# Row sums of A out of sweep 5's products, and x loaded only transposed

## The diff under test

A's row sums are no longer taken in sweep 0. Before sweep 5, x2's last feature is set to one in the operand (its true value is kept in `x2_last`), sweep 5's products then hold A's row sums in their last feature, and the weight of sweep 5's projection keeps it apart. x is no longer loaded naturally: the product of xT with a pair of weights, 128 columns wide, gives x @ W and centred x side by side; ScalarE copies x out of it and VectorE makes e. The weights are centred ahead of these products, so sweep 1's finishing doesn't centre. xT comes in three parts; two loads of weights become one.

```diff
-W_USER, W_ITEM, W_L1_0, W_L1_1, W_L1_2, W_SELF, W_NEIGH, W_UNIT = range(8)
+W_USER, W_CENTRE, W_ITEM, W_L1_2, W_SELF, W_NEIGH, W_L1_0, W_L1_1, W_UNIT = range(9)
+W_DEGREE = W_USER
+N_CENTRED = 6
+LAST = D - 1
-PROJECT = {0: W_UNIT, 1: W_UNIT, 5: W_UNIT, ...
+PROJECT = {0: W_UNIT, 1: W_UNIT, 5: W_DEGREE, ...
-E_GROUPS = [range(0, 8), range(HALF, HALF + 8), range(8, 16), range(HALF + 8, HALF + 16), range(16, HALF), range(HALF + 16, NT)]
-E_ORDER = [1, 5, 6, 2, 3, 7, 8, 4, 9]
+E_ORDER = [0, 5, 1, 6, 2, 7, 3, 8, 4, 9]
+XT_PARTS = [slice(0, C), slice(C, 3 * C), slice(3 * C, 5 * C)]
...
# loads, SyncE
-            sp.dma_start(w_sb[0:D], weights).then_inc(weights_loaded, 16)
-            sp.dma_start(w_sb[D:P], weights).then_inc(weights_loaded, 16)
-            for h in range(2):
-                sp.dma_start(xT_sb[:, h * HALF * D:(h + 1) * HALF * D], xT[:, h * HALF * D:(h + 1) * HALF * D]).then_inc(xT_loaded[h], 16)
-            for part, rows in x_parts:
-                sp.dma_start(part, x[:, rows, :]).then_inc(x_loaded, 16)
+            sp.dma_start(w_sb[:], weights[:, 0:9, :]).then_inc(weights_loaded, 16)
+            for part, cols in zip(xT_loaded, XT_PARTS):
+                sp.dma_start(xT_sb[:, cols], xT[:, cols]).then_inc(part, 16)
...
-                    if b["before"] in rowsum_of_buf:
-                        sp.wait_ge(rowsums_done, rowsum_of_buf[b["before"]] + 1)
-                elif b["slot"] in X_SLOTS:
-                    sp.wait_ge(x_copied, 2)
...
# ScalarE
+            for g, c in enumerate(E_ORDER):
+                act.wait_ge(dense_done, g + 1)
+                x_at = 0 if c * TC >= USERS // P else 1
+                nc.scalar.copy(feat[X_BUF][:, c * TC:(c + 1) * TC, :], dense_banks[g][:, :, x_at, :]).then_inc(x_copied, 1)
+            act.dma_start(w_sb[:, W_DEGREE, :], weights[:, 9, :]).then_inc(degree_loaded, 16)
...
-                    nc.scalar.activation(turned_sb[t % 2][:, r, :], tr[r % 2][:], ACT.Copy,
-                                         accum_out=rowsum[:, turns[t]["J"], tile:tile + 1]).then_inc(turn_row_copied, 1)
+                    nc.scalar.copy(turned_sb[t % 2][:, r, :], tr[r % 2][:]).then_inc(turn_row_copied, 1)
...
# TensorE ahead of step 0
-            for q in range(HALF):
...
-                    last = nc.tensor.matmul(dense_banks[g][:, q % 8 * D:q % 8 * D + D], xT_sb[part, q * P:(q + 1) * P],
-                                            w_sb[part, w, :], start=True, stop=True)
+            pe.wait_ge(weights_centred, 1)
+            for g in range(NC // 2):
+                if g in (0, 1, 3):
+                    pe.wait_ge(xT_loaded[(g + 1) // 2], 16)
+                if g >= 3:
+                    pe.wait_ge(e_ready, 2 * (g - 3) + 2)
+                for q in range(TC):
+                    for h in range(2):
+                        part = slice(h * D, h * D + D)
+                        first = W_USER if (h * NC // 2 + g) * TC < USERS // P else W_CENTRE
+                        last = nc.tensor.matmul(dense_banks[2 * g + h][:, q, :, :], xT_sb[part, (g * TC + q) * P:(g * TC + q + 1) * P],
+                                                w_sb[part, first:first + 2, :].rearrange("p w d -> p (w d)"), start=True, stop=True)
...
# VectorE, finishing (the degrees stand behind copy_sums in spread)
+                if degrees is not None:
+                    row_sums, dst = degrees
+                    link(V.tensor_scalar(dst, row_sums, 1.0, None, ALU.add))
+                    link(V.reciprocal(dst, dst))
...
-            def sum_rows(st):
...
-                V.tensor_reduce(rowsum[:, st["I"], st["J"] * TC:(st["J"] + 1) * TC], slot_sb[b["slot"]][:], AX.X, ALU.add).then_inc(rowsums_done, 1)
...
# sweep 4
+                    if n == s * NC:
+                        V.memset(feat[OPERAND[s + 1]][:, :, LAST], 1.0)
...
-                    last = normed(dst)
+                    link(V.scalar_tensor_tensor(x2_last[:, rows], h1[:, :, LAST], float(D) ** 0.5, r4[:], ALU.mult, ALU.mult))
+                    last = V.scalar_tensor_tensor(dst[:, :, 0:LAST], h1[:, :, 0:LAST], float(D) ** 0.5,
+                                                  r4[:].unsqueeze(2).to_broadcast([P, TC, LAST]), ALU.mult, ALU.mult)
...
# sweep 5
-                    link(V.tensor_scalar(h2[:], x2, 0.9, 1.0, ALU.mult, ALU.add))
+                    link(V.tensor_scalar(h2[:, :, 0:LAST], x2[:, :, 0:LAST], 0.9, 1.0, ALU.mult, ALU.add))
+                    link(V.tensor_scalar(h2[:, :, LAST], x2_last[:, rows], 0.9, 1.0, ALU.mult, ALU.add))
...
# sweep 1
-                    centre(src)
+                    link(V.tensor_copy(h1[:], src))
+                    spread()
...
# VectorE ahead of the steps
+            dve.wait_ge(weights_loaded, 16)
+            centred = w_sb[:, 0:N_CENTRED, :]
+            link(V.tensor_reduce(w_sum[:], centred, AX.X, ALU.add))
+            V.scalar_tensor_tensor(centred, w_sum[:].unsqueeze(2).to_broadcast([P, N_CENTRED, D]), -1.0 / D,
+                                   centred, ALU.mult, ALU.add).then_inc(weights_centred, 1)
...
+            for g, c in enumerate(E_ORDER):
+                rows = slice(c * TC, (c + 1) * TC)
+                x_at = 0 if c * TC >= UT else 1
+                dve.wait_ge(x_copied, g + 1)
+                link(V.tensor_tensor(h0[:], dense_banks[g][:, :, 1 - x_at, :], bcast4(dg_sb[:, rows]), ALU.mult))
+                V.tensor_tensor(feat[OPERAND[0]][:, rows, :], h0[:], feat[X_BUF][:, rows, :], ALU.add).then_inc(e_ready, 1)
...
```

More of the change, by code:

```diff
@@ L14 @@
 SLOTS = 18
-X_SLOTS = (16, 17)
 BLOCK = TC * C
@@ L49 @@
 EARLY = {0: range(0, NC), 1: range(1, NC)}
-W_USER, W_ITEM, W_L1_0, W_L1_1, W_L1_2, W_SELF, W_NEIGH, W_UNIT = range(8)
-PROJECT = {0: W_UNIT, 1: W_UNIT, 5: W_UNIT, 2: W_L1_0, 3: W_L1_1, 4: W_L1_2, 6: W_NEIGH}
+W_USER, W_CENTRE, W_ITEM, W_L1_2, W_SELF, W_NEIGH, W_L1_0, W_L1_1, W_UNIT = range(9)
+W_DEGREE = W_USER
+N_CENTRED = 6
+LAST = D - 1
+PROJECT = {0: W_UNIT, 1: W_UNIT, 5: W_DEGREE, 2: W_L1_0, 3: W_L1_1, 4: W_L1_2, 6: W_NEIGH}
 V_GAMMA, V_BETA, V_B0, V_B1, V_B2 = range(5)
@@ L66, with e_known_for @@
 HALF = NT // 2
-E_GROUPS = [range(0, 8), range(HALF, HALF + 8), range(8, 16), range(HALF + 8, HALF + 16), range(16, HALF), range(HALF + 16, NT)]
-E_ORDER = [1, 5, 6, 2, 3, 7, 8, 4, 9]
-def e_groups_of(j):
-    return max(g for g, tiles in enumerate(E_GROUPS) for t in range(j * TC, (j + 1) * TC) if t in tiles) + 1
+E_ORDER = [0, 5, 1, 6, 2, 7, 3, 8, 4, 9]
+XT_PARTS = [slice(0, C), slice(C, 3 * C), slice(3 * C, 5 * C)]
+def e_known_for(j):
+    return E_ORDER.index(j) + 1
 HELD_COLUMNS = 2
@@ L121, in plan @@
         rows = [r for r in EARLY if i in EARLY[r]]
-        natural = [j for j in (E_ORDER if i == 0 else range(NC)) if j not in rows]
+        natural = [j for j in ([5, 1, 6, 2, 7, 3, 8, 4, 9] if i == 0 else range(NC)) if j not in rows]
         starts = {1 + 4 * q: r for q, r in enumerate(rows)}
@@ L192, in plan @@
     for k, b in enumerate(bufs):
-        slot = min(range(SLOTS), key=lambda q: (-1 if q in X_SLOTS else -2) if held[q] is None else bufs[held[q]]["last"])
+        slot = min(range(SLOTS), key=lambda q: -1 if held[q] is None else bufs[held[q]]["last"])
         b["slot"], b["before"] = slot, held[slot]
@@ L199, in plan, with layers_kernel @@
     return steps, bufs, turns, ends
-def layers_kernel(nc, out, Anat, At, x, xT, weights, vecs, diag, par, eye):
+def layers_kernel(nc, out, Anat, At, xT, weights, vecs, diag, par, eye):
     f32 = mybir.dt.float32
@@ L266, in layers_kernel @@
     both_chunk = {st["n"] for st in steps if st["part"] == BOTH}
[L269 to L272, removed]
+    first_turn = min(k for k, st in enumerate(steps) if st["part"] == TURN)
     turned_use = {st["turn"]: k for k, st in enumerate(steps) if st["source"] == "turned"}
@@ L298, in layers_kernel @@
         acc_sb = [sb(f"acc_sb{q}", [P, C]) for q in range(2)]
-        w_sb = sb("weights_sb", [P, 8, D])
+        w_sb = sb("weights_sb", [P, 9, D])
+        w_sum = sb("weight_sums", [P, N_CENTRED])
         v_sb = sb("vectors_sb", [P, 5, D])
         dg_sb = sb("row_scale", [P, NT])
+        x2_last = dg_sb
         par_sb = sb("par_sb", [P, 4])
@@ L304, in layers_kernel @@
         eye_sb = sb("eye_sb", [P, P])
-        spare = sb("rowsums_then_x3T", [P, C])
-        rowsum = spare[:, 0:NC * NT].rearrange("p (c t) -> p c t", c=NC)
+        x3T = sb("x3T", [D, C])
         rdeg = sb("rdeg", [P, NT])
@@ L318, in layers_kernel @@
         turned_sb = [partial[:, q * TC:(q + 1) * TC, :] for q in range(2)]
-        x3T = spare[0:D, :]
         acc = [ps(f"acc{q}", [P, C]) for q in range(2)]
         acc_next = [ps(f"acc_next{q}", [P, C]) for q in range(2)]
-        nat = [ps(f"nat{q}", [P, 2, TC, D]) for q in range(2)]
+        nat_banks = [ps(f"nat{q}", [P, C]) for q in range(2)]
+        nat = [b[:].rearrange("p (a t d) -> p a t d", a=2, d=D) for b in nat_banks]
         tr = [ps(f"transposed{q}", [P, C]) for q in range(2)]
@@ L328, in layers_kernel @@
```

(97 more changed lines are left out.)

## What the kernel has to compute

```python
# L0: 2048 user rows, 3072 item rows
e  = par[0] * par[1] * (diag[:, None] * x @ W) + x         # W_u, diag_u, par_u for users; W_i, ... for items
x1 = LN(x + (LN(A @ (A.T @ e)) * gamma + beta + x))
# L1: w = A * A, elementwise
h = x1
for W, b in ((W0, b0), (W1, b1), (W2, b2)):
    h = (w @ h) @ W.T + b
x2 = LN(x1 + h)
# L2
x3 = LN(x2 + 1 - 0.1 * x2 - 0.01 * sum(x2 * (A @ x2), axis=1))
# L3
neigh = (A @ x3) / (sum(A, axis=1) + 1)
out = LN(x3 + concat([x3, neigh]) @ W3.T)
```

## Where the time went without the edit

| | before |
|---|---|
| median of 3 runs | 1333.66 us (1333.37 to 1333.82) |
| the profiled execution: its time, its span | 1333.62 us, 1331.7 us |
| TensorE matmuls busy | 1312.5 us (99%) |
| VectorE busy | 451.8 us (34%), of it the 81 row sums (L653) 180.4 us |
| ScalarE busy | 449.6 us (34%) |
| transposes on TensorE (L506, 128 x 128) | 304 records, 41.5 us |
| a VectorE operation on 128x256 in the finishing (L596, L598, L606) | 0.42 us |
| DMA share of 16 engines, all queues | 92.6% |
| HBM read | 481.29 MB |

### Its profile

One profiled execution on the slowest core, in us unless ns is written; L12 is line 12 of the kernel. 1 busy time (PEld: TensorE's weight loads), 2 busy tenths in 40 slices (PEclk: granted clock), 3 DMA queues, 4 the chain that ended last, 5 costly groups with the idle time before them and its releaser, 6 DMA issues.

```text
span 1331.7 us, 15342 instructions
## 1 busy us (share of the span) xinstructions
PE 1312.5 (99%) x6512; PEld 516.9 (39%) x6512; DVE 451.8 (34%) x669; ACT 449.6 (34%) x373; POOL 50.7 (4%) x55
## 2 busy tenths in 40 slices
PE   7999999999999999999999999999999999999997
PEld 4343444433333333444334444333333444433332
DVE  6777667754222232110011010132111533211323
ACT  1121211212344489655566564045573000000000
POOL 0000000011000000000000000000000000000001
PEclk9999999999999999999999999999999999999999
DMA  9999999999999999998799995899749999979996
GB/s 380 421 421 421 421 421 422 421 420 421 421 421 422 420 406 422 334 324 312 256 377 351 318 325 191 310 422 360 257 160 389 421 392 314 321 252 368 421 420 252
DMA packets 72323, 483.60 MB, mean 363 GB/s; under 512 B 12992, under 2 KB 13248, under 8 KB 13760
## 3 DMA queue, kind: packets, MB, share of 16 engines
q1 hardware_dynamic: 66400, 481.06, 91.9%
q10 hardware_dynamic: 5856, 1.56, 0.5%
HBM read 481.29 MB, written 1.31 MB: 362 GB/s over the span
## 4 chain that ended last, share of the span: by engine, by line
PE 91%; DMA 6%; issue 1%; SPq 1%; DVE 0%; POOLq 0%; POOL 0%; DVEq 0%
PE acc L532 42%; PE acc_next L521 26%; PE acc_next L532 18%; DMA slot<-in_A_natural 4%; DMA slot<-in_A_transposed 2%; PE nat L547 2%; PE transposed L506 2%; SPq L399 1%; PE transposed L570 0%; PE transposed L559 0%; POOLq L284 0%; SPq L386 0%; POOL row_rstd L455 0%; SPq L384 0%; SPq L382 0%
## 5 line engine op out<-in xcount | busy, mean ns | idle before, releaser
L532 PE MATMUL acc<-slot,features 128*64 128x512 f32 x2720 | 625.2, 596 | 5.1 <-DMA slot<-in_A_natural 5.1
L432 ACT ACTIVATE slot<-slot 128x2048 f32<-128x2048 f32 x210 | 394.4, 1905 | 353.7 <-PE acc L532 139.9
L521 PE MATMUL acc_next<-slot,features 128*128 128x512 f32 x792 | 346.2, 595 | 0.0
L532 PEld LDWEIGHTS acc<-slot,features 128*64 128x64 f32 x2720 | 186.2, 137 | 356.4 <-issue 346.5
L532 PE MATMUL acc_next<-slot,features 128*64 128x512 f32 x1144 | 266.2, 593 | 0.0
L521 PEld LDWEIGHTS acc_next<-slot,features 128*128 128x128 f32 x792 | 148.5, 190 | 186.2 <-issue 181.6
L627 DVE TENSOR_TENSOR acc_sb<-acc,partial 128x512 f32<-128x512 f32 x47 | 32.5, 691 | 457.3 <-issue 201.2
L653 DVE TENSOR_REDUCE rowsums_then_x3T<-slot 128x4 f32<-128x2048 f32 x81 | 180.4, 2280 | 7.1 <-DMA slot<-in_A_natural 6.4
L532 PEld LDWEIGHTS acc_next<-slot,features 128*64 128x64 f32 x1144 | 80.6, 137 | 157.8 <-issue 155.0
L420 ACT ACTIVATE partial<-transposed 128x512 f32<-128x512 f32 x76 | 44.7, 594 | 210.1 <-PE transposed L506 210.1
L455 POOL TENSOR_TENSOR row_rstd<-row_square_sum,minus_half 128x4 f32<-128x4 f32 x50 | 50.4, 1008 | 1277.6 <-DVE row_square_sum L599 1277.6
(11 more groups left out here) (58 smaller groups left out, 214.1 us busy)
## 6 DMA issues: line engine op xcount, KB each, us to landing
slot<-in_A_transposed SPq DMA_DIRECT2D x375, 1024.0 KB, 10.3
slot<-in_A_natural SPq DMA_DIRECT2D x81, 1024.0 KB, 27.2
partial<-in_xT SPq DMA_DIRECT2D x2, 640.0 KB, 5.5
out<-features ACTq DMA_DIRECT2D x10, 128.0 KB, 17.5
slot<-in_x SPq DMA_DIRECT2D x1, 1024.0 KB, 8.0
weights_sb<-in_weights SPq DMA_DIRECT2D x2, 128.0 KB, 2.9
slot<-in_x SPq DMA_DIRECT2D x1, 256.0 KB, 8.2
vectors_sb<-in_vecs ACTq DMA_DIRECT2D x1, 160.0 KB, 5.0
```

The source lines that it names most:

```text
L432: nc.scalar.activation(slot_sb[bufs[dst]["slot"]][:], source[:], ACT.Square).then_inc(squares_done, 1)
L521: last = nc.tensor.matmul(bank[:], feats[:, st["J"] * TC + q, low:low + 2, :].rearrange("p b d -> p (b d)"), a[:, q, :], start=NEXT in fir ...
L532: last = nc.tensor.matmul(bank[half, :], x_op[:, st["J"] * TC + q, :], a[:, q, :], start=part in first and q < 2, stop=ends_here and q >= 2)
```

## On the chip

The edit hardly moved the run time (-0.25%).

| | before | after |
|---|---|---|
| median | 1333.72 us (10 runs, 1333.37 to 1334.07) | 1330.18 us (10 runs, 1329.90 to 1331.09) |
| the profiled execution: its time, its span | 1333.62 us, 1331.7 us | 1330.84 us, 1328.8 us |
| VectorE busy | 451.8 us | 272.5 us |
| HBM read | 481.29 MB | 480.04 MB |

The ratio of the times is 0.9975, with a 95% interval of 0.9967 to 0.9984: 3.5 us faster. The profiled execution after is one of the slower of its ten, so between the two traces there are 2.9 us of span to explain.

What follows compares the result with a forecast made beforehand. TensorE was taken to bind the whole span, but the loads its first fifth. From 1333.66 us, 3.0 us came off for blocks landing earlier, other terms being absorbed, hidden or worth nothing: 1330.7 us, range 1329.4 to 1332.4.

Steps and rivals of the forecast that it cites:

- The loads bind at the start, and a shorter queue is worth its bytes: Load queue ahead of all blocks: 1.31 MB removed, about 65 KB of weights added, so blocks land some 3.0 us earlier.
- Which load sets the rest: Chain of waits: the load landing at 258.3 us sets the gain, moving 3.0 us; from there on TensorE's own work.
- TensorE's part ahead of the steps: Products before the first step: 80 records at 0.137 us, 11 us not 9; first step near 16.5 us, 0.7 us later.
- The waits for blocks absorb what TensorE does earlier or later: TensorE's waits for natural blocks, 5.1 us in all, absorb the first step's 0.7 us delay, so the loads set the time.
- Row sums off VectorE and ScalarE are worth nothing: 81 row sums on VectorE (180 us) and ScalarE's accumulators: engines TensorE did not wait for, so no gain.
- The longer finishing in sweeps 4 and 5 stays hidden: Finishing a chunk grows 0.2 to 0.4 us, hidden behind steps; if exposed in all 20 chunks, 6 us slower.

## Afterwards

### Why the time fell by 3.5 us, and where the prediction was right and wrong

The main cause is the load of x, 1.31 MB, that no longer stands ahead of the blocks of A. With that load alone taken out of the kernel before, the time was 1330.53 us, 3.1 us less than the 1333.59 us of the kernel before beside it; with a load of the same size put back into the kernel after, it was 1333.33 us, and the gain was gone. Size and mechanism agree. 1.31 MB at 421 GB/s are 3.1 us, and the DMA engines moved 420 to 422 GB/s in every slice from the second to the thirteenth of the 40, up to 430 us. In the traces of both kernels and of four variants (the load put back, the row sums left out, TensorE's first products made twice, the load of x alone left out) the kernel took 1263.1 to 1263.7 us from the landing of one and the same block, near 70 us with the load and near 67 us without it.

- **The loads bind at the start, and a shorter queue is worth its bytes.** Right. 3.0 us were predicted, 3.5 us measured and 3.1 us by the load alone. What is left, 0.3 to 0.5 us by the kernel it is taken against, lies inside the intervals, which are each about 1 us wide on either side; no run separates it.
- **Which load sets the rest.** Partly wrong. The prediction took the load that lands at 258.3 us, the last in the chain of waits. Before the change TensorE waited only 0.26 us there, and after it not at all. In the kernels with the load put back, with the first products made twice and with the load alone left out, no load there is in the chain, and the one landing at 67 to 71 us is the last that TensorE waited for. Both landings moved by about the same, 2.7 and 2.9 us, so the sum did not suffer; a change that helped only the later one would have been worth at most the 0.26 us.
- **TensorE's part ahead of the steps.** Wrong in size and sign. The products of xT ahead of the first step were to take 11 us, 80 records at 0.137 us, so that it began near 16.5 us, 0.7 us later than before. They began at 5.21 us, near the 5.5 us forecast, but took 7.4 us (to 12.58 us), and the first step began 3.2 us earlier. The term that was mis-sized is the price of a record. The first 16 took 2.08 us, 0.130 us each, near the forecast; the third 16 took 1.06 us, 0.066 us each. In the kernel with every one of these products made twice, the first 32 took 3.79 us, 0.118 us each, and the last 32 took 1.95 us, 0.061 us each. So the same record has two prices, a factor of two apart, by when it runs. The price of 0.137 us came from transposes that use all 128 rows, while these products alternate between two halves of 64 rows; whether that matters, no run shows.
- **The waits for blocks absorb what TensorE does earlier or later.** Right in mechanism: with every product ahead of the first step made twice, that step began at 16.16 us and not at 12.58 us, the waits for natural blocks went from 6.4 to 3.3 us, and the time stayed at 1330.36 us. That is why the wrong start cost the prediction nothing. The waits grew from 5.1 to 6.4 us with the change, where the prediction had them shrink: TensorE's first step came 3.2 us earlier and took 1.1 us less, while the blocks near 70 us came 2.7 us earlier.
- **Row sums off VectorE and ScalarE are worth nothing.** Right. 179 us of VectorE's time went, and with the row sums alone taken out of the kernel before the time was 1333.59 us, the same as before, with an interval of about 1 us on either side. Ending the 21.7 us in which the load queue waited for VectorE bought nothing either: the DMA engines were full with these waits in place.
- **The longer finishing in sweeps 4 and 5 stays hidden.** Right by the trace: TensorE's list of waits after the change has no row for a finished chunk, and the time behind the landing near 67 us is the same in the kernel after and in the kernel before with only the load of x left out, which lacks the added operations: 1263.31 and 1263.34 us.

The Trainium skill, page "DMA: Bandwidth & Descriptors", section "Bandwidth", gives 425 GB/s for a 16 MB transfer and a fabric ceiling of 435 GB/s. The traces here show 421 GB/s sustained, 1% and 3% below these. By them a queue that shows 421 has little left to win but fewer bytes.

### What to carry to other kernels

Where a kernel starts bound by its loads and goes on bound by an engine, expect each byte ahead of the first block to cost its time at the sustained rate, as 1.31 MB cost 3.1 us here. What the engines do in that stretch does not matter as long as it fits into their waits for the loads: here a first step 3.6 us later was absorbed by 6.4 us of waits. Find the last landing that the engine truly waited for, by its idle time, and not only by its place in the chain of waits: a chain can pass through a load that held the engine up for 0.26 us. And a wait of the load queue for a busy engine need not be a cost: the 21.7 us here cost nothing, as the rate row shows the DMA engines full throughout.

### What the runs showed of the hardware

The same first step of eight records took 1.94 us in the kernel after, 2.99 us in the kernel before, and 3.64 us in the kernel before with only the load of x left out; a record of the products ahead of it took 417 ns before, and in the kernel after 272 ns from the third group on, though it is twice as wide. The duration of L470's records (min/median/max ns), kernel before and then kernel after:

```profile
L470 PE MATMUL acc<-weights_sb,partial x32: 417/417/472, 7.0 to 10.3; 64*128 64x64 f32 x32
L470 PE MATMUL nat<-weights_sb,partial x32: 417/417/417, 10.5 to 13.7; 64*128 64x64 f32 x32
```

```profile
L470 PE MATMUL nat<-weights_sb,partial x32: 272/273/418, 7.1 to 12.4; 64*128 64x128 f32 x32
L470 PE MATMUL transposed<-weights_sb,partial x16: 272/272/272, 8.6 to 9.4; 64*128 64x128 f32 x16
```

The granted clock reads 1.00 in both kernels from the first record on, the full level of 2.4 GHz, so the row of the clock does not tell these stretches apart and the durations do. One trace does show the lower level, 1.2 GHz. In the kernel after with a load of 1.31 MB put back, TensorE waited 2.29, 0.58 and 1.52 us for loads, the last until 19.78 us, and the granted clock read 0.50 from 20.5 to 23.3 us. The row gives start and end, us, busy time of PE, PEld, DVE, ACT and POOL, then the clock, the DMA share and GB/s:

```profile
20.50:23.30 2.80, 2.80 (x9) 0.64 (x6) 0.00 (x0) 0.00 (x0) 0.00 (x0) 0.50 1.01 421
```

The step of eight records that began at 19.78 us took 3.40 us there and not 1.94. The 3.64 us above is as slow as that, at a clock that reads 1.00, so the slow stretches may have run at the lower level without the row showing it; what made them slower is left open. The Trainium skill, page "TensorE: Matmul & The Clock Gate", section "Seeing it yourself", warns that the clock's events in a trace were seen to be unreliable; these durations fit that, and prove no more than that. In this kernel none of it is worth time, as the block that sets the rest lands later, near 67 or 70 us.
